# Reordering the setup of a one-core adaLN attention and MoE kernel: loads by batch, modulation of batch 0 spread by TensorE, later statistics inside the first steps

**Profiler page.** The page is one execution under the profiler, slowest core; times in us unless marked ns, Lnnn a source line. Parts: engine busy times, 40 slices in busy tenths (PEclk is TensorE's granted clock), DMA queues, the critical chain, the costliest instruction groups (busy, mean ns, idle before and its releaser), DMA issues.

```text
span 450.4 us, 8220 instructions
## 1 busy us (share of the span) xinstructions
PE 370.5 (82%) x2627; PEld 324.4 (72%) x2628; DVE 348.0 (77%) x1349; ACT 267.7 (59%) x816; POOL 196.8 (44%) x214
## 2 busy tenths in 40 slices
PE   2577999999999999999999999997456668999300
PEld 0566889998998998999899899886345434888200
DVE  3767798899989989989989989976677754565176
ACT  1438878888878887887888898784000103433004
POOL 4037676852553543444445435433130027774500
PEclk9959999999999999999999999999859859999855
DMA  9895000000000000000000000000089306530053
GB/s 184 284 335 97 1 1 1 1 1 2 1 1 2 1 1 1 2 1 1 1 2 1 1 1 2 1 1 2 0 221 318 71 8 52 50 27 17 5 182 93
DMA packets 34298, 22.27 MB, mean 49 GB/s; under 512 B 15528, under 2 KB 31288, under 8 KB 34128
## 3 DMA queue, kind: packets, MB, share of 16 engines
q1 hardware_dynamic: 32016, 19.89, 16.2%
q0 software_dynamic: 1280, 1.67, 4.1%
q10 hardware_dynamic: 960, 0.20, 0.2%
HBM read 17.16 MB, written 5.57 MB: 50 GB/s over the span
## 4 chain that ended last, share of the span: by engine, by line
PE 66%; DVE 21%; DMA 4%; ACT 3%; issue 3%; SPq 1%; POOL 1%; POOLq 0%; ACTq 0%; DVEq 0%
PE banks L730 15%; PE banks L732 14%; PE banks L731 14%; PE banks L771 8%; PE banks L960 5%; PE banks L948 4%; DVE kT L1121 2%; DMA xr<-in_L_attn_x_dram 2%; DVE S L1116 2%; PE banks L892 2%; ACT S L595 1%; DVE pT L1121 1%; ACT kT L636 1%; DMA xe_sb<-h_dram,token_of 1%; PE banks L870 1%
## 5 line engine op out<-in xcount | busy, mean ns | idle before, releaser
L491 POOL TENSOR_TENSOR S<-S,rowinv 128x512 f32<-128x512 f32 x64 | 93.9, 1468 | 128.8 <-DVE rowinv L1143 128.8
L595 ACT ACTIVATE S<-S,rowmin 128x128 f32<-128x128 f32 (+1 forms) x256 | 113.6, 447 | 35.1 <-DVE rowmin L1116 35.1
L1116 DVE CUSTOM_DVE_ANT_0 S<-banks,bias_sb 128x128 f32<-128x128 f32 (+1 forms) x256 | 76.0, 353 | 17.3 <-PE banks L732 17.1
L1121 DVE TENSOR_TENSOR pT<-banks,pT 128x512 fp32r<-128x512 f32 x96 | 65.8, 685 | 6.6 <-ACT pT L608 6.2
L771 PE MATMUL banks<-ident,S 128*128 128x128 f32 x384 | 57.6, 272 | 1.7 <-DVE pT L1121 1.6
L608 ACT ACTIVATE pT<-banks 128x512 fp32r<-128x512 f32 x96 | 56.3, 587 | 3.5 <-PE banks L771 3.5
L595 ACT ACTIVATION_READ_ACCUMULATOR S<-S,rowmin 128x1 f32 x256 | 49.1, 192 | 0.0
L1121 DVE TENSOR_TENSOR kT<-banks,kT 128x512 fp32r<-128x512 f32 x64 | 43.1, 687 | 5.5 <-ACT kT L636 4.6
L636 ACT ACTIVATE kT<-banks 128x512 fp32r<-128x512 f32 x64 | 37.4, 599 | 15.7 <-PE banks L732 13.0
L771 PEld LDWEIGHTS banks<-ident,S 128*128 128x128 f32 x384 | 44.3, 140 | 2.6 <-DVE pT L1121 2.3
L1121 DVE TENSOR_TENSOR u_r<-banks,u_r 128x512 fp32r<-128x512 f32 x64 | 43.5, 680 | 3.1 <-ACT u_r L620 3.0
(11 more groups left out here) (236 smaller groups left out, 869.1 us busy)
## 6 DMA issues: line engine op xcount, KB each, us to landing
mod<-mod_dram SPq DMA_DIRECT2D x1, 2304.0 KB, 10.7
bias_sb<-band_dram SPq DMA_DIRECT2D x1, 2048.0 KB, 9.9
w_sb<-in_L_ffn_W_dram SPq DMA_DIRECT2D x1, 2048.0 KB, 13.5
y_got<-ye_dram SPq DMA_DIRECT2D x4, 512.0 KB, 5.5
ye_dram<-zeros SPq DMA_DIRECT2D x1, 1024.0 KB, 13.1
h_dram<-hn SPq DMA_DIRECT2D x1, 1024.0 KB, 7.2
ye_dram<-hn SPq DMA_DIRECT2D x1, 1024.0 KB, 9.1
out_dram<-out_sb SPq DMA_DIRECT2D x4, 256.0 KB, 2.2
```

The costliest lines, as they stand in the source:

```text
L491: t_(part, part, rowinv[:, r, HG * k:HG * k + HG].unsqueeze(2) .to_broadcast([P, HG, hi - lo]), op=ALU.mult).then_inc(normed, 1)
L595: nc.scalar.activation(part, part, ACT.Exp, scale=-1.0, bias=rowmin[:, r, k:k + 1], accum_out=rowsum[:, r, k:k + 1]).then_inc(expd, 1)
L1116: v.tensor_tensor_reduce(out=dst, in0=src, in1=row, scale=-1.0, scalar=3e38, op0=ALU.add, op1=ALU.min, accum_out=rowmin[:, r, col:col + 1] ...
L1121: return v.tensor_tensor(dst, src, high.bitcast(f32), op=ALU.subtract)
```

**Starting point.**

| what | value |
|---|---|
| median of 3 runs | 451.78 us (451.64 to 453.49) |
| the profiled execution's own time, and its span | 452.14 us, 450.4 us |
| PE, DVE, ACT, POOL busy | 82%, 77%, 59%, 44% of the span |
| attention stretch 56 to 320 us, PE busy | 43.96 of the first 44.00 us, 214.43 of the next 220.00 us |
| DMA share from 0 to 26 us, PE busy there | 0.95, 9.90 us |
| silu of c ended; product with wmod ended (L718) | 5.67 us; 8.64 us |
| copies of the modulation rows out of PSUM (L1011, L1012) | 0.68 us at 8.68, 0.40 us at 9.28 |
| ScalarE copy of one 128x512 bank (L577) | 0.60 us |
| transposing h of batch 0 (L725), then its two parts (L1061, L1063) | 0.69 us, then 0.42 and 0.42 us |
| Wv and Wp issued, and to landing | 14.61 us + 11.9 us; 18.21 us + 10.7 us |

**Task.**

```python
# x (8, 256, 128); c (8, 128); 16 heads of 64; 8 experts, top 2
mod = (silu(c) @ wmod).reshape(8, 6, 1, 128)
sa, ca, ga, sb, cb, gb = (mod[:, k] for k in range(6))
ga, gb = (2 * (g >= 0) - 1) * maximum(abs(g), 0.25)   # for each of the two
h = layernorm(x) * (1 + ca) + sa
x = x + ga * attention(h, Wq, Wk, Wv, Wp, bp, rel_table)   # causal, relative bias, softmax
h = layernorm(x) * (1 + cb) + sb
x = x + gb * moe(h, Wr, br, W1, b1, W2, b2, gamma, beta)   # top-2 routing, capacity, layernorm
```

**Change tried.** x of batches 0 and 1 is loaded first, on ScalarE's queue, and the other six follow on SyncE's. VectorE makes the statistics of these four tiles alone before step 0, and then h of batch 0 with a modulation that TensorE spreads over the partitions with a one-row matmul. The statistics of the other twelve tiles are made in step 0 (8 tiles), step 1 (4 tiles and the aggregation) and steps 2 and 3 (the 13 links of the root). Transposes of Wq and Wk wait for one load each; q = 3, 6, 7 move into step 0, so that step 0 waits for two low parts of A and step 2 for all four. GpSimd makes the band, and makes h of batches 2 to 7 in steps 4 to 9 instead of 1 to 6. The bias table comes in four parts; the order of the loads behind it changes. `h_r`, `hTq` and `kT` get memory of their own.

```diff
-        TRANSPOSES, G_IN_STEP = (0, 1, 2, 3, 8, 9), ((), (8, 9), (10, 11, 12), (13,))
+        TRANSPOSES, G_IN_STEP = (0, 1, 2, 3, 8, 9), ((3, 6, 7), (8, 9), (10, 11, 12), (13,))
+        W_ORDER = (0, 1, 2, 4, 5, 3, 6, 7, 8, 9, 10, 11, 12, 13)
+        MOD_BANK = 3
...
 SyncE:
-            sp.dma_start(xr[:, TPB:, :], x_tiles[:, TPB:, :]).then_inc(ld_x, 16)
-
+            sp.dma_start(xr[:, 2 * TPB:, :], x_tiles[:, 2 * TPB:, :]).then_inc(ld_x, 16)
...
+            sp.wait_ge(band_made, 1)
+            sp.dma_start(band_dram, band[:, :]).then_inc(st_band, 16)
+            sp.wait_ge(st_band, 16)
+            bias_of(0)
             sp.wait_ge(modrow_made, 1)
             sp.dma_start(mod_dram, modrow[:, :, :].rearrange("b a n -> b (a n)")).then_inc(st_mod, 16)
...
+            sp.dma_start(wv[:, :, :], Wv.rearrange("h c d -> c h d")).then_inc(ld_wp, 16)
             sp.wait_ge(st_mod, 16)
             sp.dma_start(mod[:, 0:2, :, :]...mod_dram[0:2, :].partition_broadcast(P)
                          ).then_inc(ld_mod0, 16)
...
             sp.dma_start(wp_sb[:, :, :], Wp.rearrange("(g p) n -> p g n", p=P)).then_inc(ld_wp, 16)
+            for g in range(1, NHG):
+                bias_of(g)
...
 GpSimd:
-                if at < B - 1:
-                    input_of(at + 1)
-                if at == B - 1:
+                if at == 0:
+                    pool.wait_ge(stats_made, 1)
+                    pool.wait_ge(ld_mod0, 16)
+                    input_of(1)
+                if NHG <= at < NHG + B - 2:
+                    input_of(at - NHG + 2)
+                if at == NHG + B - 2:
                     nc.gpsimd.memset(hn[:, NT:, :], 0.0).then_inc(hn_chain, 4)
...
 TensorE:
-            for q in range(8):
+            for q in W_ORDER[0:2]:
+                weights(q)
+            pe.wait_ge(scales_made, 1)
+            pe.wait_ge(one_made, 1)
+            mm(banks[:, MOD_BANK, 0:2 * C], one_row[:, :], modrow[0:1, SA:CA + 1, :].rearrange("b a n -> b (a n)"),
+               start=True, stop=True).then_inc(mod_spread, 1)
+            for q in W_ORDER[2:5]:
                 weights(q)
...
                     if at == 0:
-                        pe.wait_ge(wt_low, 4)
+                        pe.wait_ge(wt_low, 2)
...
 VectorE:
+            own, rest = slice(0, 2 * TPB), slice(2 * TPB, NT)
+            dve.wait_ge(ld_x0, 16)
+            link(spreads(own))
+            link(moments(own))
+            for j in range(RSQRT_STEPS):
+                last = root_step(own, j)
...
             dve.wait_ge(mod_ready, 2)
...
+            dve.wait_ge(hn0_made, 1)
+            dve.wait_ge(mod_spread, 1)
+            link(v.tensor_tensor(hn[:, 0:TPB, :], hn[:, 0:TPB, :], spread(CA), op=ALU.mult))
+            v.tensor_tensor(hn[:, 0:TPB, :], hn[:, 0:TPB, :], spread(SA), op=ALU.add).then_inc(hcur_made, 1)
...
-            for q in range(4, 8):
-                weight_low(q)
             dve.wait_ge(hT_ready, 1)
...
+            for q in (4, 5):
+                weight_low(q)
...
 VectorE, inside the steps:
+                if at in (2, 3) and place in PLACES[at]:
+                    ln1(PLACES[at][place])
...
+                if at == 1:
+                    spreads(slice(NT - 4, NT)).then_inc(spread_made, 1)
...
+                if at == 0:
+                    dve.wait_ge(ld_x, 16)
+                    spreads(slice(rest.start, NT - 4)).then_inc(spread_made, 1)
+                    for q in (6, 7):
+                        weight_low(q)
+                if at == 1:
+                    dve.wait_ge(spread_made, 2)
+                    moments(rest).then_inc(ln1_dve, 1)
```

More of the change, by code:

```diff
@@ L156, in adaln_attention_moe_kernel @@
         wp_sb = sb("wp_sb", [P, H // 2, C], f32, attn)
+        h_r = sb("h_r", [P, 2, 2, TPB, C], f32r, attn)
+        hTq = sb("hTq", [P, 2, 2, T], f32r, attn)
+        kT = sb("kT", [P, 2, 2, HG, T], f32r, attn)
         start = ExitStack()
@@ L168, in adaln_attention_moe_kernel @@
         wv = sb("wv", [P, H, D], f32, start)
+        one_row = sb("one_row", [1, P], f32, start)
         start.close()
-        h_r = sb("h_r", [P, 2, 2, TPB, C], f32r, attn)
-        hTq = sb("hTq", [P, 2, 2, T], f32r, attn)
-        kT = sb("kT", [P, 2, 2, HG, T], f32r, attn)
         u_r = sb("u_r", [P, 2, 2, HG, T], f32r, attn)
@@ L208, in adaln_attention_moe_kernel @@
         ld_x0 = sem("ld_x0")
-        ld_x, ld_w, ld_wp, ld_c, ld_mod, ld_tab, ld_small, ld_bias, st_band = (
-            sem(n) for n in ("ld_x", "ld_w", "ld_wp", "ld_c", "ld_mod", "ld_tab", "ld_small",
-                             "ld_bias", "st_band"))
+        ld_x, ld_wq, ld_wk, ld_wp, ld_c, ld_mod, ld_tab, ld_small, st_band = (
+            sem(n) for n in ("ld_x", "ld_wq", "ld_wk", "ld_wp", "ld_c", "ld_mod", "ld_tab", "ld_small", "st_band"))
+        ld_bias = [sem(f"ld_bias{g}") for g in range(NHG)]
+        one_made, band_part, scales_made, mod_spread, hn0_made, spread_made, ln1_dve = (
+            sem(n) for n in ("one_made", "band_part", "scales_made", "mod_spread", "hn0_made", "spread_made", "ln1_dve"))
         ld_w1, ld_w2, ld_b2 = sem("ld_w1"), sem("ld_w2"), sem("ld_b2")
@@ L364, in _, with bias_of @@
             sp.dma_start(wmod_sb[:, :], wmod).then_inc(ld_mod, 16)
-            sp.dma_start(wqk[:, 0, :, :], Wq.rearrange("h c d -> c h d")).then_inc(ld_w, 16)
-            sp.dma_start(wqk[:, 1, :, :], Wk.rearrange("h c d -> c h d")).then_inc(ld_w, 16)
+            sp.dma_start(wqk[:, 0, :, :], Wq.rearrange("h c d -> c h d")).then_inc(ld_wq, 16)
+            sp.dma_start(wqk[:, 1, :, :], Wk.rearrange("h c d -> c h d")).then_inc(ld_wk, 16)
             x_tiles = x.rearrange("b (t p) n -> p (b t) n", p=P)
-            sp.dma_start(xr[:, TPB:, :], x_tiles[:, TPB:, :]).then_inc(ld_x, 16)
+            sp.dma_start(xr[:, 2 * TPB:, :], x_tiles[:, 2 * TPB:, :]).then_inc(ld_x, 16)
+            def bias_of(g):
+                sp.dma_start(bias_sb[:, HG * g:HG * g + HG, :],
+                             bass.AP(band_dram.tensor, HG * g * BAND, [[1, P], [BAND, HG], [1, T]])).then_inc(ld_bias[g], 16)
+            sp.wait_ge(band_made, 1)
+            sp.dma_start(band_dram, band[:, :]).then_inc(st_band, 16)
+            sp.wait_ge(st_band, 16)
+            bias_of(0)
             sp.wait_ge(modrow_made, 1)
             sp.dma_start(mod_dram, modrow[:, :, :].rearrange("b a n -> b (a n)")).then_inc(st_mod, 16)
-            sp.wait_ge(band_made, 1)
-            sp.dma_start(band_dram, band[:, :]).then_inc(st_band, 16)
+            sp.dma_start(wv[:, :, :], Wv.rearrange("h c d -> c h d")).then_inc(ld_wp, 16)
             sp.wait_ge(st_mod, 16)
@@ L427, in _ @@
                                     ).then_inc(id_made, 1)
+            nc.gpsimd.memset(one_row[:, :], 1.0).then_inc(one_made, 1)
             nc.gpsimd.memset(zeros[:, :], 0.0).then_inc(zero_set, 1)
@@ L453, in _ @@
             t_ = nc.gpsimd.tensor_tensor
+            far = T - REL - 1
+            pool.wait_ge(ld_tab, 32)
+            nc.gpsimd.memset(band[:, far:], NEG).then_inc(band_part, 1)
+            nc.gpsimd.tensor_copy(band[:, 0:far], tabT[:, 0:1].to_broadcast([H, far])).then_inc(band_part, 1)
+            pool.wait_ge(band_part, 2)
+            nc.gpsimd.tensor_copy(band[:, far:far + REL + 1], tabT[:, 0:REL + 1]).then_inc(band_made, 1)
             def input_of(b):
@@ L467, in step @@
             def step(m, at, w):
[L468 to L471, removed]
+                if at == NHG:
                     pool.wait_ge(ld_modr, 16)
+                    pool.wait_ge(stats_made, 2)
                 b = w - 2
@@ L565, in _ @@
         def _(act):
-            act.dma_start(xr[:, 0:TPB, :], x[0].rearrange("(t p) n -> p t n", p=P)).then_inc(ld_x0, 16)
+            act.dma_start(xr[:, 0:2 * TPB, :], x[0:2].rearrange("b (t p) n -> p (b t) n", p=P)).then_inc(ld_x0, 16)
             act.dma_start(tabT[:, :], rel_table.rearrange("r h -> h r"), allow_slow_non_contiguous=True).then_inc(ld_tab, 16)
@@ L571, in weights_out @@
             def weights_out(q):
-                act.wait_ge(wt_ready, q + 1)
+                act.wait_ge(wt_ready, W_ORDER.index(q) + 1)
                 src = banks[:, W_BANK[q], :]
@@ L581, in weights_out @@
                                          scale=SCALE if q < 8 else 1.0).then_inc(wt_high if q < 8 else g_high, 1)
-            for q in range(8):
+            for q in W_ORDER[0:5]:
                 weights_out(q)
@@ L689, in weights @@
                 if q in TRANSPOSES:
-                    pe.wait_ge(ld_w if q < 4 else ld_wp, 32)
+                    pe.wait_ge(*((ld_wq, 16) if q < 2 else (ld_wk, 16) if q < 4 else (ld_wp, 32)))
                     if q >= 8:
@@ L695, in weights @@
                 elif q < 8:
-                    pe.wait_ge(wT_copied, 4)
+                    pe.wait_ge(wT_copied, 3 if q < 6 else 4)
                 else:
@@ L841, in step @@
                     pe.wait_ge(hT_copied, w + 1)
+                    if at == 2:
```

(44 more changed lines are left out.)

**After the run.** The kernel now needs 1.5% more time.

The changed kernel takes 459.73 us (median of 4 runs, 457.26 to 460.18) against 451.71 us for the kernel before (4 runs), a ratio of 1.0152 with a 95% interval of 1.0127 to 1.0177. It is 8.0 us slower. The profiled execution took 460.18 us with a span of 458.4 us.

The account below looks back on a forecast made before the run. The prediction took the setup to bound the kernel where the change acts: step 0 7.7 us earlier, less 3 us in the first steps and 0.7 us for GpSimd's h, leaves 4.0 us, or 447.8 us, range 445.3 to 450.2 us.

Parts of the forecast that it names:

- step 0 starts 7.7 us earlier: Setup: four tiles' statistics replace the wait for all of x, then the weights set the start; step 0 near 18.4 us.
- the work moved into the first steps gives back 3 us: Steps 0 to 3: 7.2 us move onto VectorE, 2.3 us onto TensorE; about 3 us lengthen the first steps.
- GpSimd's moved work gives back up to 0.7 us: Around step 7: GpSimd's later h of batches 2 to 7 costs up to 0.7 us.
- some 4 us of them: Steps 0 to 3: VectorE, busy 7.70 of 14.00 us from 26 to 40 us, absorbs some 4 of 7.2 us.
- The forecast start of step 0, 18.4 us: Setup: from Wk at about 11.5 us, spread, transposes, copy, products, h and low parts, with engine gaps, give 18.4 us.
- The wait for all of x: Setup: the old chain waits for x until 14.01 us; afterwards four tiles' statistics can start from about 5.7 us.
- Wk landed at 11.5 us, as forecast: Setup: the weights set the start, the sum to step 0 running from Wk at about 11.5 us.
- The way named for a slower kernel: Steps 1 and 2 wait for Wv and Wp, no earlier than 28.9 us; VectorE's 7.2 us add in full: 453 us.

**Why the prediction was wrong.**

The prediction was 447.8 us, a gain of 4.0 us made of three terms: step 0 starts 7.7 us earlier, the work moved into the first steps gives back 3 us, GpSimd's moved work gives back up to 0.7 us. The kernel became 8.0 us slower (459.73 against 451.71 us). The main cause is that the moved work was put where it does hold up the pipeline, and was priced far too low. GpSimd's h in steps 4 to 9 costs 4.6 us. In the first steps VectorE's statistics and TensorE's half clock together cost 9.2 us, where the forecast had 3 us for the moved work and nothing for the clock.

- **GpSimd's h of batches 2 to 7, forecast at up to 0.7 us, costs 4.6 us.** That part of the change alone, on the old kernel, took 457.01 us against 452.37 us. The other way round, spreading this work over steps 4, 5, 6, 8, 12 and 16 in the changed kernel brought it from 8.0 to 3.6 us over the kernel before. The forecast gave no working for its 0.7 us. GpSimd of the kernel before is busy for 44% of the whole span, but for 31.27 of the 44.00 us from 56 to 100 us, where the moved work fell, and what counts is the step. In step 7 it was busy without a gap from 81.19 us on, with 4.9 us of products of gamma and beta, and 3.0 us of h in front of them pushes out the softmax scaling of step 8. In step 9 the same 3.0 us stands in front of the update of x. VectorE sat idle for 2.86 us ahead of a statistic of x, while the bias additions of its step stood behind it in its program. TensorE then waited for 2.16 us, and its clock was at the half level from about 111.2 to 114.6 us. With only the batch of step 9 moved to step 12, the old kernel with late h was 2.4 instead of 4.6 us above the kernel before.
- **The first steps, forecast to give back 3 us, gave back 8.6 us.** In the profiles step 0 was 5.9 us ahead and step 4 was 2.7 us behind. The items moved onto VectorE were sized well: 12 statistics, an aggregation and 13 root links. The step that failed is that VectorE, busy for 7.70 of 14.00 us from 26 to 40 us, could take in some 4 us of them, which priced this work as if all that it could cost was its own time. In the chain of the changed kernel 4 statistics stand at 29.25 us and the aggregation at 31.70 us, right ahead of the first bias addition. By step 3 the lead was gone: VectorE's first bias addition of that step started at 41.79 us, and at 41.77 us in the kernel before. With these items left out (mean 0 and factor 1 set instead) the kernel with GpSimd's work spread out took 449.75 us instead of 455.97 us, 6.2 us less, but then TensorE's clock also stayed at its full level from 23.6 to 60 us. With filler matmuls (whose results nobody reads) in the setup, leaving them out was worth 4.3 us (445.85 against 451.09 us, each against the kernel before on its own chip, 451.42 and 452.37 us). In the profile with the fillers and all of VectorE's work, the first steps gave back 3.5 us (8.1 us ahead in step 0, 4.6 us in step 4): about the 3 us of the forecast. So what the term missed came mostly with the clock, as far as one profile of each kernel can tell.
- **TensorE's clock was not in the sum.** The forecast start of step 0, 18.4 us, was sized with products that had run at the full clock. In the profiled execution the clock had fallen to half at about 12.3 us, sixteen records of products took 3.09 us where thirty-two had taken 2.82 us, and step 0 started at 20.17 us; the same happened again in step 0 with q = 6 and 7. Near 43 us, behind a wait in which TensorE was busy for 0.63 of 2 us, the clock fell a second time and the lag grew from 1.0 us to 2.7 us in one step. With 29 filler matmuls in the setup's gaps the kernel with GpSimd's work spread out took 451.09 us instead of 455.97 us. In its profile sixteen records took 1.71 us and step 0 started at 17.98 us, so at the full clock the forecast of 18.4 us was nearly right.
- **What was right, and what was luck.** The wait for all of x did leave the path, and a lag reached by step 11 does stay to the end: 7.8 us there and 7.8 us at the last group. Wk landed at 11.5 us, as forecast, but it was not what the start waited for: TensorE waited for the modulation rows from VectorE, spread them at 11.72 us, and its transposes of Wk behind that, at 12.40 us, waited for no load. That the sum began at 11.5 us was luck. The way named for a slower kernel, that Wv and Wp land no earlier than 28.9 us, did not occur: they landed at 20.7 and 25.0 us, and their transposes ran at 29.90 us, after 31.88 us before. Only with the fillers did TensorE wait for Wp, 0.21 us, and 1.07 us without the later statistics as well.

The terms add up roughly. From the changed kernel's +8.0 us, spreading GpSimd's work takes 4.4 us; from there leaving out the statistics and keeping the clock up together take 9.2 us (some 3 us to either side) and leave a kernel 5.6 us faster than before (445.85 against 451.42 us), 2.1 us short of the 7.7 us that the early start alone had promised.

What stays open: the times of single executions of these kernels spread more than those of the kernel before (453.54 to 458.88 us with GpSimd's work spread out, 451.11 to 453.97 us for the kernel before on the same chip). The profiles show the clock falling and rising at different moments from one execution to the next, which would do it, but only one execution of each kernel has a profile, so how much of a median is due to the clock was not measured apart from the filler run. Nor is it shown how the 4.6 us of GpSimd's work divide between steps 7 and 9: the medians give step 9 2.2 us and the profiles 3.6 us.

**What to carry to other kernels.**

Work moved within a kernel is not free just because the engine that gets it is idle half of the time. Look at the exact step and at what follows it in that engine's program, and put it behind what other engines wait for, in a step that has an idle gap ahead of its next wait. A short job for which another engine waits (here the update of x) goes ahead of work that nobody needs yet. A wait of TensorE can cost more than its own length: in three of the profiles here its clock was at the half level for 3 us or more behind one. When a change takes a long wait out of a setup, ask which of the things that now set the end run on TensorE, and at which granted clock they were timed.

**What the runs showed of the hardware that had not been expected.**

- The moment at which TensorE's clock falls is not fixed by the program. With the same old setup it was at full level until 21.9 us in the profile of the kernel before, until about 19.3 us in that of the old kernel with GpSimd's h in steps 4 to 9, and at 0.50 from 12 to 18 us in that of the same kernel with one batch of it moved from step 9 to step 12. Nor does the clock fall behind every stretch with little work: with the fillers TensorE was busy for 0.51 and 0.95 us of the two stretches of 2 us from 34 to 38 us, and the clock stayed at 1.00. Twenty-nine matmuls of 256 columns, about 3.7 us of TensorE (1.25, 0.71 and 1.69 us in the profile of the kernel with fillers and without the later statistics) in gaps where it had nothing else to do, went with the full level in every stretch from 8 to 60 us in the profile with the fillers alone.
- A 128x12 instruction of VectorE, which takes 0.17 us elsewhere, took 1.54 us. Timeline of the changed kernel:

```profile
35.95 2.89 POOL L508 TENSOR_TENSOR S<-S,rowinv 128x512 f32<-128x512 f32 x2 [10.00 <-DVE rowinv L1188]
...
37.33 1.54 DVE L1026 SCALAR_TENSOR_TENSOR nwt<-nwt 128x12 f32<-128x12 f32 x1
```

It ended at 38.87 us, and GpSimd's scaling, which reads its tile from SBUF, at 38.84 us. One root link moved in between the k parts thus cost 1.4 us of VectorE's queue, eight times its own duration. The Trainium skill, page "SBUF — State Buffer", section "Who interferes with whom", says that a VectorE instruction with two SBUF inputs contends with a GpSimd instruction that reads SBUF, that the ports they share are locked for one of them at a time, and that the order of issue decides which one blocks. The two rows agree with it. No run here took this one stall away by itself.
